# SyncE's queue behind each routing reordered: pads, rows, then the residual's store; residual and counts at other blocks

**Profile.** One profiled execution on the slowest core, in us unless ns is written; L12 is line 12 of the kernel. 1 busy time (PEld: TensorE's weight loads), 2 busy tenths in 40 slices (PEclk: granted clock), 3 DMA queues, 4 the chain that ended last, 5 costly groups with the idle time before them and its releaser, 6 DMA issues.

```text
span 584.9 us, 10193 instructions
## 1 busy us (share of the span) xinstructions
PE 521.7 (89%) x3432; PEld 337.4 (58%) x3433; DVE 356.0 (61%) x1176; ACT 354.0 (61%) x314; POOL 118.4 (20%) x96
## 2 busy tenths in 40 slices
PE   7787879666799897989899999999899999999994
PEld 5332323102265443535454555788799999999993
DVE  4899997898875799885799986375111111111110
ACT  1679999988998988999978998241011111111110
POOL 2000000050001162501252111145222222222222
PEclk9698989777899999999989999999899999999998
DMA  4102940065212036322227533348765555555541
GB/s 128 38 0 74 422 162 1 1 194 208 83 72 82 10 115 204 114 82 91 80 79 216 179 106 94 104 152 258 220 180 181 181 180 180 180 180 180 171 95 22
DMA packets 32831, 77.47 MB, mean 132 GB/s; under 512 B 4471, under 2 KB 25591, under 8 KB 26647
## 3 DMA queue, kind: packets, MB, share of 16 engines
q1 hardware_dynamic: 24848, 67.22, 33.0%
q0 software_dynamic: 7344, 9.72, 9.0%
q10 hardware_dynamic: 599, 0.02, 0.1%
HBM read 60.65 MB, written 16.29 MB: 132 GB/s over the span
## 4 chain that ended last, share of the span: by engine, by line
PE 57%; DVE 18%; ACT 14%; DMA 4%; SPq 3%; issue 3%; POOL 0%; DVEq 0%; POOLq 0%
PE h_ps L706 19%; PE y_bank L718 19%; PE rho L671 12%; DVE hbuf L877 9%; ACT hbuf L559 8%; ACT hbuf L565 3%; PE misc L651 2%; DMA out<-x_res 2%; SPq L369 1%; PE xsT_bank L694 1%; SPq L370 1%; PE xsT_bank L660 1%; PE misc L642 1%; DVE stats L844 1%; ACT hgT L588 1%
## 5 line engine op out<-in xcount | busy, mean ns | idle before, releaser
L559 ACT ACTIVATE hbuf<-hbuf 128x2048 f32<-128x2048 f32 (+2 forms) x160 | 246.9, 1594 | 39.0 <-DVE hbuf L877 38.9
L877 DVE TENSOR_SCALAR hbuf<-featT,txtb 128x512 f32<-128x512 f32 x525 | 216.2, 480 | 19.4 <-PE rho L671 18.2
L671 PE MATMUL rho<-hbuf,wpad 128*32 128x512 f32 x1232 | 174.7, 647 | 34.7 <-ACT hbuf L565 19.8
L706 PEld LDWEIGHTS h_ps<-xsT,w_st 128*128 128x128 f32 x1280 | 151.1, 194 | 26.8 <-issue 25.2
L706 PE MATMUL h_ps<-xsT,w_st 128*128 128x128 f32 x1280 | 157.1, 280 | 1.2 <-issue 1.2
L718 PE MATMUL y_bank<-w_sb,hgT 128*128 x640 | 152.5, 389 | 2.0 <-DVE y_sb L1049 2.0
L718 PEld LDWEIGHTS y_bank<-w_sb,hgT 128*128 128x128 f32 x640 | 119.3, 193 | 38.2 <-issue 23.5
L588 ACT ACTIVATE hgT<-h_ps 128x1024 f32<-128x1024 f32 x40 | 40.8, 1021 | 165.7 <-PE h_ps L706 165.6
L510 POOL DMA_INDIRECT out<-y_sb,meta x40 | 68.4, 1711 | 302.1 <-DMA out<-y_sb,meta 128.1
L671 PEld LDWEIGHTS rho<-hbuf,wpad 128*32 128x32 f32 x1232 | 30.0, 112 | 120.8 <-ACT hbuf L565 46.1
L1035 DVE COPY xsT<-xsT_bank 128x256 f32<-128x256 f32 x40 | 16.9, 423 | 87.2 <-PE xsT_bank L694 87.2
(11 more groups left out here) (131 smaller groups left out, 189.6 us busy)
## 6 DMA issues: line engine op xcount, KB each, us to landing
w_st<-in_w SPq DMA_DIRECT2D x40, 1024.0 KB, 4.9
w_sb<-in_w SPq DMA_DIRECT2D x8, 1024.0 KB, 13.4
xs<-row_scratch SPq DMA_DIRECT2D x40, 132.5 KB, 4.5
row_scratch<-pad SPq DMA_DIRECT2D x33, 132.5 KB, 20.7
x_res<-in_x SPq DMA_DIRECT2D x4, 512.0 KB, 4.8
out<-x_res SPq DMA_DIRECT2D x4, 512.0 KB
hgT<-in_x SPq DMA_DIRECT2D x3, 512.0 KB, 4.2
out<-y_sb,meta POOLq DMA_INDIRECT x40, 6.5
```

The costliest lines, as they stand in the source:

```text
L559: ins = s.activation(h, h, ACT.Tanh)
L671: ins = t.matmul(rho[q % 2][32 * j:32 * j + 32, :], wpad[:, c, 31 - r:63 - r], hbuf[:, k % HB, j, :], start=(k == 0), stop=(last and c == ...
L706: ins = t.matmul(h_ps[:, k * P:(k + 1) * P], w1_st[:, par, c, k * P:(k + 1) * P], xsT[:, c, :], start=(c == 0), stop=(c == DC - 1))
L877: ins = v.tensor_scalar(hbuf[:, k % HB, j:j + 1, :], featT[:, c, q:q + 1, :], txtb[:, c, bb, CG * r + j:CG * r + j + 1], None, ALU.add)
```

**Old kernel.**

- time, median of 3 runs: 585.92 us (585.22 to 586.15)
- the profiled execution: 587.28 us, of which its span is 584.9 us
- PE busy: 521.7 us (89%)
- PEld busy: 337.4 us (58%)
- DVE busy: 356.0 us (61%)
- ACT busy: 354.0 us (61%)
- POOL busy: 118.4 us (20%)
- granted TensorE clock, mean: 0.949 of full speed

**Task.**

```python
h = tanh(txt_proj[:, None] + feat_proj[:, :, None] + b)    # every token x 77 text positions x 256
rho = einsum('bftd,d->bft', h, w); att = softmax(rho)      # masked
txt_h = att @ textual_features
x = x + tanh(g_xattn) * (tanh(txt_h . Wcw) * layernorm(x) + tanh(txt_h . Wcb))
# mixture of 8 experts, each token takes its best 2
probs = softmax(layernorm(x) @ router_w.T); vals, idx = top_k(probs, 2)
out = x + tanh(g_ffn) * sum_e w_e * (gelu(layernorm(x) @ w1[e].T) @ w2[e].T)
```

**Change tried.** The diff, whole but for context:

```diff
@@ DVE_S @@
-                 8: ("place",), 10: ("x1",), 12: ("ranks",), 14: ("table",)}
+                 8: ("place",), 11: ("ranks",), 13: ("table",), 22: ("x1",)}
@@ def settled(q) @@
                 sp.wait_ge(scattered, 16 * 2 * TPQ * (q + 1))
-                sp.wait_ge(x1_out, 16 * (q + 1))
@@ SyncE @@
             res_load(0)
-            x1_store(0)
-            res_load(1)
             pads(0)
             sp.wait_ge(fill_in, 16)
             settled(0)
...
             rows_of(2, 3)
+            x1_store(0)
             weights_of(2)
+            res_load(1)
             rows_of(4)
             weights_of(3, 4)
-            x1_store(1)
-            res_load(2)
             pads(1)
             settled(1)
...
             rows_of(7, 8)
+            x1_store(1)
             weights_of(7)
+            res_load(2)
             rows_of(9)
...
             weights_of(9, 10)
-            x1_store(2)
-            res_load(3)
             pads(2)
             settled(2)
...
             rows_of(12)
+            x1_store(2)
             weights_of(12)
+            res_load(3)
             rows_of(13)
...
             pads(3)
             weights_of(18)
-            x1_store(3)
+            sp.wait_ge(table_ok, NQ)
+            weights_of(SURE)
             settled(3)
             rows_of(SURE)
             rows_of(SURE + 1)
-            weights_of(SURE)
+            x1_store(3)
@@ GpSimd @@
             scatter(0)
+            pool.wait_ge(x1_out, 16)
             add(0, 0)
...
+            pool.wait_ge(x1_out, 16 * 2)        # ahead of add(5, 1)
...
+            pool.wait_ge(x1_out, 16 * 3)        # ahead of add(11, 3)
...
+            pool.wait_ge(x1_out, 16 * NQ)       # ahead of add(SURE, SURE % 4)
@@ TensorE, def quarter(q) @@
-                    if q and k in PE_S:
-                        settle(PE_S[k], q - 1)
                     for name, i in todo:
...
+                    if q and k in PE_S:
+                        settle(PE_S[k], q - 1)
@@ VectorE, after the last block @@
-            settle("x1", 3, 1)
             settle("ranks", 3, 1)
             y_out(14, 2)
             settle("table", 3, 1)
+            settle("x1", 3, 1)
             x_out(17, 1)
```

More of the change, by code:

```diff
@@ L519, in _ @@
             scatter(1)
-            for i in range(2, 6):
+            for i in range(2, 5):
                 add(i, i % 4)
+            pool.wait_ge(x1_out, 16 * 2)
+            add(5, 1)
             root(2)
@@ L524, in _ @@
             scatter(2)
-            for i in range(7, 12):
+            for i in range(7, 11):
                 add(i, i % 4)
+            pool.wait_ge(x1_out, 16 * 3)
+            add(11, 3)
             root(3)
@@ L530, in _ @@
             scatter(3)
-            for i in range(14, SURE + 1):
+            for i in range(14, SURE):
                 add(i, i % 4)
+            pool.wait_ge(x1_out, 16 * NQ)
+            add(SURE, SURE % 4)
             with pool.Fori(0, QUADS) as n:
```

**Forecast.** VectorE, ScalarE and TensorE were taken as near full until about 370 us, then TensorE alone. Gains 2.9 + 1.0 + 0 - 0.2 + 3.6 + 0.5 = 7.8 took 585.92 to 578.1 us, range 575 to 583.

**After the run.** The edit saved 1.3% of the run time.

The changed kernel takes 578.69 us (median of 4 runs, 578.13 to 580.28) against 586.03 for the one before, beside it: ratio 0.9874, 95% interval 0.9848 to 0.9900. That is 7.3 us less, where 7.8 was forecast; the time lies 0.6 us from the forecast 578.1. The profiled execution took 579.2 us, its span is 577.1.

A forecast was written before the change was run, and what follows sets the result against it.

The forecast's parts named there:

- First routing: Tile 0's rows arrive earlier and ScalarE's waits at block 14 and four blocks on shrink: 2.9 us, from 2.0 to 3.8.
- Second routing: Same shuffle of steps, no wait on rows; ScalarE starts block 14 about 1.0 us earlier, bounds 0 and 1.37.
- Third routing: Block 13 later to a TensorE without slack, block 14 earlier: 0, from -0.4 to +0.4; count 0, upper bound 2.4.
- x1 at block 22: x1's 1.37 us moved to where VectorE has short waits: 0.2 lost in the first quarter concerned, bounds 0 and 1.37 each.
- Last routing: TensorE's 1.86 us wait for tile 19's rows goes, and the slow `down` behind it speeds up by 1.8: gain 3.6.
- The case of the lower bound: In the last routing the scatter lands last, a wait of 1.3 us stays, the clock may fall: gain 0.6.
- The 0.5 for smaller waits: 0.5 us gained from the smaller waits of blocks 11 and 12 that x1 leaves behind.
- The third rival: Slower: the last store delays adds 15 and 16 and the chain of adds stays behind; 599 us, chance 0.05.
- The first rival: Only transfers pay; ScalarE's gains among the blocks are eaten at blocks 22 and 13: 4.2 gained, 581.7 us, chance 0.16.
- the fourth: The change does not move the ends; some other wait fills each gap: 585.9 us, chance 0.04.
- The second: Rival for the last routing: rows of tile 19 are late behind w1; 4.8 us gained, 581.1 us, chance 0.12.
- The signs set beforehand: Wrong if ScalarE's idle time in 107 to 200 us does not fall about 3 us, or TensorE still waits on tile 19's rows.

The follow-up runs named there:

- e2: Kernel before with only SyncE's queue order and GpSimd's waits changed, VectorE's steps and count left as before; 582.23 us, ratio 0.9915 to the kernel before.
- e4: Kernel before with the new queue order behind the first routing only, and a GpSimd wait on the store before add 0; 585.36 us, ratio 0.9969.
- e9: Changed kernel with x1 back at block 10, ranks at 11 and table at 13; 582.83 us, ratio 0.9926 to the kernel before.
- e8: Changed kernel with count ahead of block 4's tile work again; 578.65 us, ratio 0.9869 to the kernel before.
- e3: Kernel before with the new queue order in the last routing only, GpSimd waiting for the store ahead of add 19; 584.30 us, ratio 0.9944.
- e1: The changed kernel measured again with no edit; 578.71 us, ratio 0.9855 to the kernel before.
- e6: Changed kernel with w1 of tile 18 behind the fifth of the last eight pads instead of behind all; 577.99 us, one time only.
- e7: Changed kernel with rows of tile 19 before its w1, w1 of 18 among the pads, quarter 3's x1 behind x_out(17) and y_out(15); 579.11 us, ratio 0.9876.
- e5: Changed kernel with the rows of tile 19 ahead of its w1, without the table wait before that w1; 578.41 us, one time only.
- e11: Changed kernel with table at block 14 and the rows of tile 19 ahead of its w1; 576.74 us, ratio 0.9816 to the kernel before.

**Why the prediction was right.**

**First routing: right.** Forecast 2.9 us, the marks show 3.2 and 3.4. The queue alone gives 2.5 (e2, e4; 2.1 was the net of its terms), the steps 0.7 to 0.9 (0.8 was computed). The unknown was the scatter's landing, put at 131 between 128.9 and 133.4. The issue of the rows at 131.19 less 1.2 puts it at 130.0 on that execution's clock, 129.3 on that of the kernel before. It was the last thing the rows waited for, as supposed, though 1.7 us earlier than put. ScalarE's new wait at block 13 came as forecast (start at 129.95, less 0.7 for the later start: 129.2).

**Second routing: right.** Forecast 1.0; 1.0 and 0.7 in the two profiles, all of it x1's (e2 has none, e9 loses it). ScalarE's wait of 1.88 at block 14 became one of 1.89 at block 13; what went is most of the one of 0.99 at block 11 (0.28 is left).

**Third routing: the term was mis-sized.** Forecast 0, measured 0.8. The step that failed is "TensorE waits only 0.43 for ScalarE at block 14 and then no more". One more wait stood behind it in the kernel before:

```profile
316.32 1.07 PE L671 MATMUL rho<-hbuf,wpad 128*32 128x512 f32 x8 [0.43 <-ACT hbuf L559]
318.12 1.06 PE L671 MATMUL rho<-hbuf,wpad 128*32 128x512 f32 x8 [0.73 <-ACT hbuf L559]
```

Both waits, 1.16 us together, went with ScalarE's lead, and one of 0.56 at block 13 came in their place. That is 0.6 of the 0.8; the rest is not put to a single wait. `count` was rightly put at 0 (e8).

**x1 at block 22: right in size.** 0.2 was taken off, the changed kernel's ScalarE runs through block 22 without a wait in two quarters and with one of 0.22 us in the third; e8 shows the cover going in one quarter, 1.1 us, within the bound of 1.37.

**Last routing: mechanism right, size too large.** Forecast 3.6, measured 2.5 and 2.7. I gave the rows 4.6 us to landing from a steady step, where one load of 1 MB is ahead of them; here two were, and it was 6.2. And I looked for no wait ahead: w1 of tile 18, behind the pads, took 6.9 and held `up` for 0.71. The 3.6 less these two waits (0.54 and 0.71) is 2.4, and 0.2 more was won before the gelu of tile 17. More than half of the gain is the clock: the `down` went from 5.34 to 3.68. The case of the lower bound did come up: the scatter landed last in e2 and e3 and TensorE waited 1.0 to 1.2 us, but the `down` kept the full clock, so 2.7 and 2.2 us were left of the gain, not 0.6. In the changed kernel pads and scatter had landed before the gelu of tile 17 let w1 of 19 go.

**The 0.5 for smaller waits** has no place of its own in the marks: the steps' 0.8 in the first routing holds it already. It was counted twice.

**Behind the last routing and in the rivals.** 144.90 from gelu 19 to 39 in both, so the steady stretch was untouched. The third rival, the store among the adds, is out: an add's cycle was 8.3 once, ahead of the store, and the chain caught up in two. The rule of the Trainium skill on completion order (DMA: Bandwidth & Descriptors, queues, rings and completion order) is not contradicted: the add issued behind the store landed by 412.25, after the store (403.97 and 6.5 us to landing). Nothing here separates it from shared bandwidth, and it cost nothing. The first rival is out, as the second and third routings kept 0.8 us each; so is the fourth. The second came half true: the rows were late behind w1, by 0.54 us, but without the slow clock.

**The signs set beforehand.** ScalarE's idle time in 107 to 200 us fell from 8.3 to 3.8 us (5.3 in e1), where about 3 less was asked. The other sign, no wait on rows at tile 19, failed: 0.54 and 0.20 us were left. By it the forecast of the last routing was wrong in that one step, the landing of the rows.

**The sum.** Forecast 2.9 + 1.0 + 0 - 0.2 + 3.6 + 0.5 = 7.8; the mean marks of after and e1 give 3.3 + 0.8 + 0.8 + 2.6 = 7.5 for the four places. The ratios of the two measurements say 7.4 and 8.5. That the total was so near is in part luck: terms too small by 0.4, 0.8 and 0.2 (first and third routing, x1 at block 22) met terms too large by 0.2, 1.0 and 0.5.

**What to carry to other kernels.**

When a buffer's store must precede some later writer, let that writer wait and not the queue that feeds everything else: the store held pads and rows back, while the first add that had to come after it was issued only at 177 us. Once such a wait is gone, ask again which of the remaining waits lands last (here the scatter) before moving anything else ahead: w1 of 18 sent early made the scatter land later, which cost little where nothing TensorE needed stood behind it (e6) and all of the gain where the next w1 did (e7). Move a step out of the stretch in which its engine is full rather than to and fro within it, and read the same marks in several profiles before crediting a microsecond to an edit.

**What the runs showed of the hardware.**

**The clock behind a short wait is not the same from one execution to the next.** Behind the same 3.0 to 3.1 us at block 23 sixteen matmuls took 2.05 in some profiles (after, e3, e5, e7, e11) and 3.79 in e9, and the stretch of 28 us varied by 2.1 us with no relation to the edits. In the second quarter, behind the same wait of 1.93 to 1.94 us, the granted clock read 0.73 then 0.84 in e8 (220 to 228 us) and 1.00 throughout in the changed kernel's profile.

**The scatter landed later when w1 of tile 18 was issued ahead of its last piece or right behind it.** From the start of the last issue to the end of SyncE's wait for it took 2.6 us in the changed kernel's first routing (127.42 to 130.0), with pads beside it and no w1. In the last routing it took 4.6 us in e5, where w1 of tile 18 went out 1.2 us behind the last issue, and 7.2 in e2 and in e3, where it went out 0.5 behind and 0.1 ahead. In e6 and e7, where it went out 3.1 ahead, it took 7.9 and 7.0. The last pad of e7 took 6.94. These are single profiles, and other transfers differ between them too.

The windows of e7 (last three columns: clock, DMA share, GB/s) show the DMA engines nearly idle in the last of those 7 us, while SyncE still waited (for the scatter to 402.8, for the last pad to 403.3):

```profile
400.00:401.00 1.00, 1.00 (x6) 0.88 (x5) 0.00 (x0) 0.00 (x0) 0.00 (x0) 1.00 1.15 264
...
402.00:403.00 1.00, 1.00 (x11) 1.00 (x10) 0.00 (x0) 0.00 (x0) 0.00 (x0) 1.00 0.08 19
403.00:404.00 1.00, 1.00 (x12) 1.00 (x11) 0.20 (x2) 0.00 (x0) 0.00 (x0) 1.00 0.06 13
```

A share of 0.06 is the work of one engine of sixteen. That it was one engine that was behind, and not several a little, is an estimate from the share alone; which one, and why, was not tried.
